# Splitting the first loads of an S5 kernel over two DMA queues

## The chip, the core and the metric

The kernel runs on one core of a Trainium2 chip. The metric is the device time of one execution in microseconds (us); the median of three executions is compared. The engines are TensorE (PE, matmuls; its weight loads are listed as PEld), VectorE (DVE), ScalarE (ACT), GpSimd (POOL) and SyncE (SP, which here only issues DMA transfers). Each engine runs its own instruction list in order; semaphores order them against one another.

## What is computed

The input x has shape (4, 2048, 512). A bidirectional S5 layer is followed by two post-layernorms and a ternary linear layer:

```
Lambda_bar = exp(Lam * Delta)            # Lam = -exp(log_real) + i*imag, Delta = exp(log_Delta)
Bu  = x @ B_bar.T                        # complex, P = 128 states
xs  = associative_scan(Lambda_bar, Bu)   # along the 2048 positions, forward and on x flipped
ys  = real(xs @ C_tilde.T) + D * x
y   = gelu(ys_fwd) + flip(gelu(ys_bwd))
x   = layernorm(x + y)
out = layernorm(x + x @ (ternary(W) * scale).T)
```

## The kernel before, in words

The 2048 positions of each of the 4 batches are cut in chunks of 512, so there are 16 chunks, each visited once for the forward and once for the backward direction: 32 "halves", numbered q = 0, 1, 2, ... For half q the tensor engine forms the input products B x (`u_products`), VectorE turns them by a table of sines and cosines (`rotate_in`), scans them, turns them back (`rotate_out`, which ends in the two instructions of L1194 and L1195 that write the states `st`), and the tensor engine multiplies the states by C (`y_products`). From step `LEAD` on the ternary layer runs beside it. Nothing is planned at run time: the order of instructions on each engine is the order of the Python loops, and semaphores hold the rest.

Only the very beginning is touched. SyncE issues these transfers in this order: the parameters `par` (3 KB, L371); the forward half of the B weights for row blocks 0 and 1 into `bt_raw` (256 KB, L374); x's first chunk for row blocks 0 and 1 (512 KB, L375); the same two for row blocks 2 and 3; the backward half of B (512 KB, L376); C, D, x's second chunk, the ternary weights, x's third chunk, and later chunks. `bt_raw` lies in the buffer `g`, x's first chunk in `x_b`, so the trace shows them as `g<-bt_dram` and `x_b<-x_dram`.

What depends on them:

- GpSimd waits for `par`, computes `exps` (L879), and VectorE's `tables_setup` (L1072 to L1107) starts its chain of small and 512-wide instructions from `exps`. It makes the phases of both directions and goes without another wait into `rotate_in(0)`, `scan(0)` and `rotate_out(0)`.
- The tensor engine runs `warm_up` (matmuls on a constant tile, L522 and L525; the second part also primes the `py` banks), then `u_products(0)` and `u_products(1)` on the raw fp32 x and B (L427; 16 rows in the trace for each of the two halves). Inside half 0 it waits for row blocks 0 and 1 first, later for row blocks 2 and 3.
- ScalarE rounds B to `bt_hi` (`weights_high`, L587) and makes the sines (`first_turn` L591, L592; `tables` L596, L597). From half 2 on the tensor engine works on parts: x_hi, x_lo, bt_hi, bt_lo (L437, L443); `bt_lo` and `x_lo` come from GpSimd (L934, L947).
- The product banks in PSUM are three: halves 0 and 3 share one, halves 1 and 4 another, half 2 has the third. So before half 3 `u_products` waits for the states of half 0:

```
o = in_banks_before(q)
if o is not None:
    pe.wait_ge(rotated, o + 1)
    if scan_of(o) and not beside(o):
        pe.wait_ge(st_ready, NUMBER[scan_of(o)] + 1)
```

ScalarE issues one DMA in the kernel before, the last half of the last store (L765).

Of the kernel before, what the change touches and what calls it, by code (L numbers as in the profile page):

```python
# [20 lines left out]
F_, B_ = 0, 1  # L21
# [3 lines left out]
ORDER = (0, 3, 1, 2)  # L25
# [127 lines left out]
def build(nc, x_d, bt_d, ct_d, wt_d, d_d, par_d, out_d):  # L153
# [5 lines left out]
    with ctx:  # L159
# [104 lines left out]
        par = sb("par", [6])  # L264
# [24 lines left out]
        def x_raw(i):  # L289
            return x_b[:, i, :, :] if i < 2 else x_a[:, :, :]  # L290
# [37 lines left out]
        @block.sync  # L328
        def _(sp):
            def load_for_visit(i, halves=range(2)):  # L330
                b, k = divmod(i, NK)
                for e in halves:
                    if i > 2:
                        sp.wait_ge(x_lo_ready, part(i - 1, e))
                    h = slice(2 * e, 2 * e + 2)
                    sp.dma_start(x_raw(i)[:, h, :], x_d[NK * b + ORDER[k], :, h, :])\
                      .then_inc(x_first[i][e] if i < 2 else xa_loaded[e], 16)

            def load_for_scan(n):
                b, c, _ = SCANNED[n]  # L340
                if n == 2:
                    sp.wait_ge(u_done, 2)
                if n == 3:
                    sp.wait_ge(x_lo_ready, part(1, 1))
                if n == OTHER:
                    sp.wait_ge(x_lo_ready, part(NB * NK - 1, 1))
                    sp.dma_start(xb_of(n), x_d[NK * b + c]).then_inc(xc_loaded, 16)
                    return
                if n == OTHER + 2:

                    sp.wait_ge(seeded, HB * (n - 3))
                elif n >= 2:
                    sp.wait_ge(seeded, HB * (n - 1))
                sp.dma_start(xb_of(n), x_d[NK * b + c]).then_inc(xb_loaded[n % 2], 16)

            def store(pair):
                f, half = divmod(pair, 2)
                b, c, _ = FEEDS[f]
                for k in range(2):
                    t = 2 * half + k  # L360
                    columns = slice(0, H)
                    if pair == PAIRS[END] and k == 1:

                        sp.wait_ge(last_ready, 1)
                        columns = slice(0, H // 2)
                    else:
                        sp.wait_ge(final_ready, 2 * pair + k + 1)
                    sp.dma_start(out_d[NK * b + c, P * t:P * t + P, columns], res[:, t, columns])\
                      .then_inc(stored[t], 16)

            sp.dma_start(par[:, :], par_d).then_inc(par_loaded, 16)  # L371
            for e in range(2):
                h = slice(2 * e, 2 * e + 2)
                sp.dma_start(bt_raw[:, h, 0:2, :], bt_d[:, h, 0:2, :]).then_inc(bt_loaded[e], 16)  # L374
                sp.dma_start(x_raw(0)[:, h, :], x_d[ORDER[0], :, h, :]).then_inc(x_first[0][e], 16)  # L375
            sp.dma_start(bt_raw[:, :, 2:4, :], bt_d[:, :, 2:4, :]).then_inc(bt_loaded[2], 16)  # L376
            sp.dma_start(ct_raw, ct_d).then_inc(out_weights_loaded, 16)
            sp.dma_start(d_sb[:, :, :], d_d).then_inc(out_weights_loaded, 16)
            load_for_visit(1)
            sp.dma_start(wt_raw, wt_d).then_inc(wt_loaded, 16)  # L380
            load_for_visit(2)
            load_for_visit(3)

            for q in range(END + 1):
                if scan_of(q) and q <= TAIL_AT and NUMBER[scan_of(q)] >= 2 and q - 1 not in BETWEEN:
                    load_for_scan(NUMBER[scan_of(q)])
                if scan_of(q + 1) and q >= TAIL_AT:
                    load_for_scan(NUMBER[scan_of(q + 1)])
                if q in BETWEEN:
                    load_for_visit(splits(q) + 1, (0,))  # L390
                    load_for_scan(NUMBER[scan_of(q + 1)])
                    load_for_visit(splits(q) + 1, (1,))
                elif splits(q) and splits(q) + 1 < NB * NK:
                    load_for_visit(splits(q) + 1)
                if q in PAIRS:
                    store(PAIRS[q])
            for t in range(TB):
                sp.wait_ge(stored[t], 16 * (len(FEEDS) + (t == TB - 1)))

        @block.tensor  # L400
        def _(pe):
            def u_products(q, blocks):
                i, d = divmod(q, 2)
                hi, lo = x_split(i)
                out = banks(in_banks(q))
                if blocks[0] == 0:
# [6 lines that stand above are left out]
                        if beside(q - 1):  # L413
                            pe.wait_ge(st_ready, NUMBER[scan_of(q - 1)] + 1)
                    if i == 1:
                        pe.wait_ge(bt_hi_ready, d + 1)
                for e in sorted({h // 2 for h in blocks}):
                    pair = (2 * e, 2 * e + 1)
                    if i == 0:
                        if d == F_:  # L420
                            pe.wait_ge(bt_loaded[e], 16)
                            pe.wait_ge(x_first[0][e], 16)
                        elif e == 0:
                            pe.wait_ge(bt_loaded[2], 16)
                        for h in pair:
                            for c in range(2):
                                mm = nc.tensor.matmul(out[:, c, :], bt_raw[:, h, 2 * d + c, :], x_raw(0)[:, h, :],  # L427
                                                      start=(h == 0), stop=(h == HB - 1))
                        continue
                    if d == F_:  # L430
                        pe.wait_ge(x_hi_ready, part(i, e))
                    if i == 1 and e == 0:
                        pe.wait_ge(bt_lo_ready, d + 1)
                    for h in pair:
                        for bt in (bt_hi, bt_lo):
                            for c in range(2):
                                nc.tensor.matmul(out[:, c, :], bt[:, h, 2 * d + c, :], hi[:, h, :],  # L437
                                                 start=(h == 0 and bt is bt_hi), stop=False)
                    if d == F_:
                        pe.wait_ge(x_lo_ready, part(i, e))  # L440
                    for h in pair:
                        for c in range(2):
                            mm = nc.tensor.matmul(out[:, c, :], bt_hi[:, h, 2 * d + c, :], lo[:, h, :],  # L443
                                                  start=False, stop=(h == HB - 1))
                    if d == B_ and e == 0:
                        mm.then_inc(x_used, 1)
                if blocks[-1] == HB - 1:
                    mm.then_inc(u_done, 1)
# [132 lines left out]
        @block.scalar  # L581
        def _(act):
            def weights_high(d):
                for arrived in bt_loaded[0:2] if d == F_ else bt_loaded[2:3]:
                    act.wait_ge(arrived, 16)
                c = slice(2 * d, 2 * d + 2)
                nc.scalar.activation(bt_hi[:, :, c, :], bt_raw[:, :, c, :], ACT.Copy).then_inc(bt_hi_ready, 1)  # L587

# [76 lines left out]
            def seed(n, h):  # L665
                d = SCANNED[n][2]
                k, e = h % 2, h // 2
                if k == 0:
                    if n < 2:
                        act.wait_ge(x_first[n][0], 16)  # L670
                        act.wait_ge(x_first[n][1], 16)
                    else:
                        xb_arrived(act, n)
                    if n == 0 and e == 0:
                        act.wait_ge(primed, 2)
                        act.wait_ge(out_weights_loaded, 32)
                    else:

                        act.wait_ge(gelu_ready, 2 * n + e)
                nc.scalar.activation(py[:, k, :], xb_of(n)[:, h, :], ACT.Identity,  # L680
                                     scale=d_sb[:, d, h:h + 1]).then_inc(seeded, 1)
# [76 lines left out]
            def store_last_half():  # L758
# [6 lines left out]
                nc.scalar.dma_start(out_d[NK * b + c, P * t:P * t + P, columns], res[:, t, columns])\  # L765
                  .then_inc(stored[t], 16)

            first_turn()
            weights_high(F_)
            weights_high(B_)  # L770
# [579 lines left out]
```

## Time and profile before

| what | value |
|---|---|
| median of three executions | 521.14 us (520.52 to 521.17) |
| the profiled execution, whole | 520.43 us |
| its span, first to last instruction | 518.6 us |
| outside the span (520.43 - 518.6) | 1.83 us |
| TensorE busy | 506.7 us (98%) |
| VectorE busy | 412.7 us (80%) |
| ScalarE busy | 410.2 us (79%) |
| GpSimd busy | 383.1 us (74%) |
| share of TensorE in the chain that ended last | 87% |

The profile has a page with the busy times, a chain of the work that ended last, and views by stretch, engine and instruction. Times in a view are counted from the start of the span. A row of the timeline gives start, duration, engine, line, operation, output and inputs; "xN" means N instructions merged in one row, and the bracket gives the idle time before it and what ended it. The program's name for the target stands left of the arrow.

### The profile page before, as it was taken

The numbers are of one execution on the slowest core, as the hardware profiler recorded it, in microseconds if no ns is written. First come the engines' busy times: TensorE is split into PE (matmuls) and PEld (weight loads), VectorE is DVE, ScalarE is ACT, GpSimd is POOL, SyncE is SP. The second block draws the span as 40 slices with busy tenths as digits, with TensorE's granted clock in tenths as the row PEclk, the third lists the DMA queues.
The fourth block names the chain that finished last, engine by engine and source line by source line (L and its number), as shares of the span: only waits on it lengthen the run. The fifth ranks groups of instructions, "written<-read, shape, count | busy, mean of one in ns | idle before, by whom it ended". The sixth has DMA issues, their size and how long they took to land.

```text
span 518.6 us, 7147 instructions
## 1 busy us (share of the span) xinstructions
PE 506.7 (98%) x2322; PEld 413.0 (80%) x2322; DVE 412.7 (80%) x680; ACT 410.2 (79%) x669; POOL 383.1 (74%) x267
## 2 busy tenths in 40 slices
PE   8999999999999999999999999999999999999995
PEld 5588887878888888888888888888888887777784
DVE  8999999976794887983799577987579488887586
ACT  3766497698888888888879888898888878888873
POOL 7999367578767586868857787686876756699974
PEclk9999999999999999999999999999999999999999
DMA  8425989564458476384467836476445658541223
GB/s 285 201 83 162 217 197 250 161 150 162 162 130 233 125 203 204 134 216 118 142 164 218 228 123 174 125 216 175 164 162 121 149 137 244 125 160 42 83 112 132
DMA packets 24581, 85.41 MB, mean 165 GB/s; under 512 B 2912, under 2 KB 4192, under 8 KB 20448
## 3 DMA queue, kind: packets, MB, share of 16 engines
q1 hardware_dynamic: 19792, 68.04, 38.3%
q0 software_dynamic: 4608, 16.78, 17.9%
q8 instruction: 19, 0.31, 0.2%
q14 instruction: 18, 0.15, 0.1%
q10 hardware_dynamic: 144, 0.13, 0.1%
HBM read 68.16 MB, written 16.78 MB: 164 GB/s over the span
## 4 chain that ended last, share of the span: by engine, by line
PE 87%; ACT 4%; POOL 4%; issue 2%; DMA 1%; DVE 1%; SPq 0%; DVEq 0%; POOLq 0%; ACTq 0%
PE pu L437 19%; PE py L463 10%; PE py L465 10%; PE py L473 10%; PE pu L443 9%; PE pf L513 8%; PE pf L508 8%; PE pf L495 4%; PE pu L427 3%; POOL st_lo L959 2%; PE pu L513 2%; POOL s_lo L983 1%; PE pu L508 1%; PE pf L437 1%; ACT g L705 1%
## 5 line engine op out<-in xcount | busy, mean ns | idle before, releaser
L463 PE MATMUL py<-st_hi,ct_hi 128*128 128x512 f32 x256 | 102.5, 400 | 3.1 <-ACT py L680 3.0
L998 POOL TENSOR_TENSOR g<-g 128x1024 f32<-128x1024 f32 x32 | 76.7, 2401 | 33.7 <-ACT g L705 33.7
L465 PE MATMUL py<-st_hi,ct_lo 128*128 128x512 f32 x256 | 99.9, 390 | 0.0
L1145 DVE TENSOR_TENSOR prod<-pu,tab 128x1024 f32<-128x1024 f32 x30 | 36.7, 1223 | 69.8 <-PE pu L443 68.6
L983 POOL TENSOR_TENSOR s_lo<-g,s_hi 128x1024 fp32r<-128x1024 f32 x32 | 76.8, 2400 | 17.3 <-ACT s_hi L726 17.3
L959 POOL TENSOR_TENSOR st_lo<-st,st_hi 128x1024 fp32r<-128x1024 f32 x32 | 77.0, 2405 | 14.9 <-ACT st_hi L646 14.9
L680 ACT ACTIVATE py<-x_b,d_sb 128x512 f32<-128x512 f32 x124 | 80.8, 684 | 5.2 <-ACT g L705 0.4
L705 ACT ACTIVATE g<-py 128x1024 f32<-128x1024 f32 x64 | 65.0, 1016 | 21.5 <-PE py L473 21.5
L473 PE MATMUL py<-st_lo,ct_hi 128*128 128x512 f32 x256 | 68.7, 390 | 0.4 <-POOL st_lo L959 0.4
L947 POOL TENSOR_TENSOR x_lo<-x_a,x_hi 128x1024 fp32r<-128x1024 f32 x24 | 58.0, 2418 | 11.8 <-ACT x_hi L640 11.8
L437 PE MATMUL pu<-x_hi,bt_hi 128*128 128x512 f32 x200 | 61.8, 390 | 0.0
L437 PE MATMUL pu<-x_hi,bt_lo 128*128 128x512 f32 x200 | 61.6, 389 | 0.0
L463 PEld LDWEIGHTS py<-st_hi,ct_hi 128*128 128x128 f32 x256 | 48.1, 188 | 15.1 <-issue 5.6
L1175 DVE TENSOR_TENSOR_SCAN pu<-rho,carry,pu 128x512 f32<-128x512 f32 x44 | 54.1, 1276 | 4.4 <-ACT pu L662 4.0
L473 PEld LDWEIGHTS py<-st_lo,ct_hi 128*128 128x128 f32 x256 | 48.0, 188 | 11.0 <-POOL st_lo L959 0.8
L513 PE MATMUL pf<-wc,s_lo 128*128 128x512 f32 x208 | 55.9, 390 | 0.3
L508 PE MATMUL pf<-wc,s_hi 128*128 128x512 f32 x208 | 55.7, 390 | 0.0
L465 PEld LDWEIGHTS py<-st_hi,ct_lo 128*128 128x128 f32 x256 | 48.2, 188 | 9.0
L443 PE MATMUL pu<-x_lo,bt_hi 128*128 128x512 f32 x200 | 53.6, 390 | 0.0
L993 POOL DMA_DIRECT2D g<-x_dram x32 | 29.2, 911 | 27.1 <-ACT g L705 26.9
L646 ACT ACTIVATE st_hi<-st 128x1024 fp32r<-128x1024 f32 x32 | 33.7, 1054 | 19.1 <-DVE st L1195 10.6
L513 PEld LDWEIGHTS pf<-wc,s_lo 128*128 128x128 f32 x208 | 38.9, 188 | 9.1 <-POOL s_lo L983 1.1
(175 smaller groups left out, 1031.6 us busy)
## 6 DMA issues: line engine op xcount, KB each, us to landing
x_b<-x_dram SPq DMA_DIRECT2D x29, 1024.0 KB, 5.7
g<-x_dram POOLq DMA_DIRECT2D x32, 512.0 KB, 7.6
out_dram<-res SPq DMA_DIRECT2D x63, 256.0 KB, 2.0
x_a<-x_dram SPq DMA_DIRECT2D x28, 512.0 KB, 4.6
x_b<-x_dram SPq DMA_DIRECT2D x4, 512.0 KB, 7.3
g<-ct_dram SPq DMA_DIRECT2D x1, 1024.0 KB, 8.2
g<-wt_dram SPq DMA_DIRECT2D x1, 1024.0 KB, 11.0
x_a<-x_dram SPq DMA_DIRECT2D x1, 1024.0 KB, 8.7
```

Of the source, the lines that this page charges most:

```text
L437: nc.tensor.matmul(out[:, c, :], bt[:, h, 2 * d + c, :], hi[:, h, :], start=(h == 0 and bt is bt_hi), stop=False)
L443: mm = nc.tensor.matmul(out[:, c, :], bt_hi[:, h, 2 * d + c, :], lo[:, h, :], start=False, stop=(h == HB - 1))
L463: nc.tensor.matmul(py[:, k, :], ct_hi[:, 2 * d + c, P * h:P * h + P], st_hi[:, c, :], start=False, stop=False, skip_group_check=True)
L465: mm = nc.tensor.matmul(py[:, k, :], ct_lo[:, 2 * d + c, P * h:P * h + P], st_hi[:, c, :], start=False, stop=False, skip_group_check=True)
L473: mm = nc.tensor.matmul(py[:, k, :], ct_hi[:, 2 * d + c, P * h:P * h + P], st_lo[:, c, :], start=False, stop=(c == 1), skip_group_check=True)
L508: nc.tensor.matmul(bank, s_hi[:, pair % 2, h, P * k:P * k + P], wc[:, h, :], start=False, stop=False, skip_group_check=True)
L513: mm = nc.tensor.matmul(bank, s_lo[:, pair % 2, h, P * k:P * k + P], wc[:, h, :], start=False, stop=(h == HB - 1), skip_group_check=True)
L680: nc.scalar.activation(py[:, k, :], xb_of(n)[:, h, :], ACT.Identity, scale=d_sb[:, d, h:h + 1]).then_inc(seeded, 1)
L705: nc.scalar.activation(dst, py[:, :, :], ACT.Gelu).then_inc(gelu_ready, 1)
L959: nc.gpsimd.tensor_tensor(st_lo[:, :, :], st[:, :, :], st_hi[:, :, :].bitcast(f32), ALU.subtract).then_inc(st_lo_ready, 1)
L983: nc.gpsimd.tensor_tensor(s_lo[:, pair % 2, :, :], g[:, G_SLOT[FEEDS[f][0:2]], :, W * e:W * e + W], s_hi[:, pair % 2, :, :].bitcast(f32), ...
L998: nc.gpsimd.tensor_tensor(total, total, g2[:, e, :, :], ALU.add).then_inc(added, 1)
```

## The change

The parameters and part of the first block are issued from ScalarE's queue, ahead of everything else on that engine. Of the first row-block pair, block 0 of B and of x comes from SyncE and block 1 from ScalarE; the second pair is not split, its B part comes from SyncE and its x part from ScalarE. The semaphores of the first pair then get two increments of 16, so its waits ask for 32.

```
-            sp.dma_start(par[:, :], par_d).then_inc(par_loaded, 16)
-            for e in range(2):
-                h = slice(2 * e, 2 * e + 2)
-                sp.dma_start(bt_raw[:, h, 0:2, :], bt_d[:, h, 0:2, :]).then_inc(bt_loaded[e], 16)
-                sp.dma_start(x_raw(0)[:, h, :], x_d[ORDER[0], :, h, :]).then_inc(x_first[0][e], 16)
+            sp.dma_start(bt_raw[:, 0, 0:2, :], bt_d[:, 0, 0:2, :]).then_inc(bt_loaded[0], 16)
+            sp.dma_start(x_raw(0)[:, 0, :], x_d[ORDER[0], :, 0, :]).then_inc(x_first[0][0], 16)
+            sp.dma_start(bt_raw[:, 2:4, 0:2, :], bt_d[:, 2:4, 0:2, :]).then_inc(bt_loaded[1], 16)
             sp.dma_start(bt_raw[:, :, 2:4, :], bt_d[:, :, 2:4, :]).then_inc(bt_loaded[2], 16)
...
-                            pe.wait_ge(bt_loaded[e], 16)
-                            pe.wait_ge(x_first[0][e], 16)
+                            pe.wait_ge(bt_loaded[e], 16 * (2 - e))
+                            pe.wait_ge(x_first[0][e], 16 * (2 - e))
...
-                for arrived in bt_loaded[0:2] if d == F_ else bt_loaded[2:3]:
-                    act.wait_ge(arrived, 16)
+                if d == F_:
+                    act.wait_ge(bt_loaded[0], 32)
+                    act.wait_ge(bt_loaded[1], 16)
+                else:
+                    act.wait_ge(bt_loaded[2], 16)
...
-                        act.wait_ge(x_first[n][0], 16)
+                        act.wait_ge(x_first[n][0], 16 * (2 - n))
...
+            nc.scalar.dma_start(par[:, :], par_d).then_inc(par_loaded, 16)
+            nc.scalar.dma_start(bt_raw[:, 1, 0:2, :], bt_d[:, 1, 0:2, :]).then_inc(bt_loaded[0], 16)
+            nc.scalar.dma_start(x_raw(0)[:, 1, :], x_d[ORDER[0], :, 1, :]).then_inc(x_first[0][0], 16)
+            nc.scalar.dma_start(x_raw(0)[:, 2:4, :], x_d[ORDER[0], :, 2:4, :]).then_inc(x_first[0][1], 16)
             first_turn()
             weights_high(F_)
```

## Rows read from the trace of the kernel before

**Rows 1.** Busy time of each engine by stretch (us), with granted clock and DMA.
```profile
0.00:7.00 7.00, 5.05 (x29) 4.89 (x29) 5.09 (x18) 1.58 (x3) 4.06 (x19) 1.00 0.65 176
7.00:21.00 14.00, 14.00 (x33) 6.34 (x34) 13.45 (x22) 7.61 (x11) 12.52 (x19) 1.00 0.89 362
21.00:26.41 5.41, 5.41 (x24) 4.16 (x23) 5.24 (x6) 5.41 (x8) 5.41 (x4) 1.00 0.00 0
26.41:78.60 52.19, 52.18 (x231) 42.91 (x230) 51.08 (x56) 34.33 (x43) 39.00 (x23) 1.00 0.64 166
```

**Rows 2.** Timeline of the tensor engine, 0 to 28 us: start, duration, instruction.
```profile
3.72 2.33 PE L525 MATMUL py<-over_h 128*128 128x128 f32 x16
7.00 13.97 PE L427 MATMUL pu<-x_b,g 128*128 128x512 f32 x32 [0.94 <-DMA x_b<-x_dram]
20.40 1.03 PE L437 MATMUL pf<-x_hi,bt_hi 128*128 128x512 f32 x2
22.66 1.07 PE L443 MATMUL pf<-x_lo,bt_hi 128*128 128x512 f32 x4
23.57 0.62 PE L437 MATMUL pf<-x_hi,bt_hi 128*128 128x512 f32 x2
25.39 1.07 PE L443 MATMUL pf<-x_lo,bt_hi 128*128 128x512 f32 x4
26.41 0.70 PE L437 MATMUL pu<-x_hi,bt_hi 128*128 128x512 f32 x2
```

**Rows 3.** Timeline of VectorE, 2 to 27 us.
```profile
2.70 0.43 DVE L1076 COPY st<-st 128x512 f32<-128x512 f32 x1
3.60 0.16 DVE L1078 SCALAR_TENSOR_TENSOR pairs<-exps 128x2 f32<-128x2 f32 x1 [0.47 <-POOL exps L879]
...
16.55 1.20 DVE L1145 TENSOR_TENSOR prod<-pu,tab 128x1024 f32<-128x1024 f32 x1
...
25.63 0.68 DVE L1195 TENSOR_TENSOR st<-prod,pu 128x512 f32<-128x512 f32 x1
```

**Rows 4.** Timeline of SyncE's DMA issues, 0 to 4 us.
```profile
0.74 0.39 SPq L371 DMA_DIRECT2D par<-par_dram  x1
1.19 0.42 SPq L374 DMA_DIRECT2D g<-bt_dram  x1
1.66 0.47 SPq L375 DMA_DIRECT2D x_b<-x_dram  x1
2.65 0.47 SPq L375 DMA_DIRECT2D x_b<-x_dram  x1
3.15 0.65 SPq L376 DMA_DIRECT2D g<-bt_dram  x1
```

**Rows 5.** Timeline of GpSimd, 2 to 24 us.
```profile
2.43 1.04 POOL L879 TENSOR_TENSOR exps<-e_const,par 128x4 f32<-128x4 f32 x1 [1.23 <-DMA par<-par_dram]
16.71 2.38 POOL L934 TENSOR_TENSOR bt_lo<-g,bt_hi 128x1024 fp32r<-128x1024 f32 x1 [0.36 <-DVE g L1107]
19.04 4.73 POOL L947 TENSOR_TENSOR x_lo<-x_b,x_hi 128x1024 fp32r<-128x1024 f32 x2
```

**Rows 6.** Timeline of ScalarE: its start, its second table load, its DMA issue.
```profile
0.75 1.28 ACT L591 ACT_TABLE_LOAD   x1 [0.75 <-PEq L1343]
5.58 0.20 ACT L591 ACTIVATE first_sin<-first_phase 128x2 f32<-128x2 f32 x1 [3.55 <-DVE first_phase L1092]
...
40.39 1.06 ACT L612 ACTIVATE ct_hi<-g 128x1024 fp32r<-128x1024 f32 x1 [4.03 <-POOL g L952]
41.47 1.28 ACT L705 ACT_TABLE_LOAD   x1
43.02 1.03 ACT L705 ACTIVATE g<-py 128x1024 f32<-128x1024 f32 x1 [0.27 <-PE py L473]
...
516.32 0.37 ACTq L765 DMA_DIRECT2D out_dram<-res  x1
```

**Rows 7.** DMA packets in the stretches 1.5 to 2.0 and 2.5 to 3.0 us.
```profile
DMA packets 141, 0.00 MB, mean 6 GB/s; under 512 B 141, under 2 KB 141, under 8 KB 141
...
DMA packets 149, 0.15 MB, mean 303 GB/s; under 512 B 1, under 2 KB 149, under 8 KB 149
```

**Rows 8.** DMA issues by target: count, KB each, median us from issue to landing.
```profile
par<-par_dram SPq DMA_DIRECT2D x1, 3.0 KB, 1.6
g<-bt_dram SPq DMA_DIRECT2D x1, 512.0 KB, 7.0
out_dram<-res SPq DMA_DIRECT2D x1, 128.0 KB, 1.7
out_dram<-res ACTq DMA_DIRECT2D x1, 128.0 KB, 1.8
```

## The prediction

> **What bounds the kernel now.** I first read the busy times by stretch [rows 1]. From 7.00 us on the tensor engine is never idle: 14.00 of 14.00 us, 5.41 of 5.41, 52.18 of 52.19. All its early idle time lies before 7.00 us, where it is busy for 5.05 us. The granted clock is 1.00 in all four stretches, the upper of the two levels (2.4 GHz). VectorE is nearly as full: 13.45 of 14.00 us and 51.08 of 52.19. So two engines run side by side without a gap, and the question at each meeting point is which of them comes last.
>
> Next the tensor engine's timeline [rows 2]. Warm-up ends at 3.72 + 2.33 = 6.05 us; the first real matmul (L427) starts at 7.00, after 0.94 us of waiting for x's first blocks. That wait is what the change can reach on this engine: at most 0.94 us, however early the data land. Halves 0 and 1 then take until half 2 starts at 20.40, and half 2 until half 3 starts at 26.41. Between the two row-block pairs of half 2 the step from L443 to the next L437 is 23.57 - 22.66 = 0.91 us. The last L443 of half 2 starts at 25.39, so half 3 was due at 25.39 + 0.91 = 26.30 and started at 26.41: a wait of 0.11 us. The view puts no idle time there since the modelled ends of matmuls overlap; one finds the wait by comparing steps.
>
> What is it? Half 3 reuses half 0's bank and may not start before VectorE has written the states of half 0. That is L1195, from 25.63 to 26.31 [rows 3], 0.10 us before the matmul at 26.41. So at half 3 VectorE comes last, and the tensor engine has 0.11 us to spare, no more. A semaphore that is set and seen costs about such a 0.1 us.
>
> Then VectorE's timeline upstream [rows 3]. It waits once, 0.47 us before 3.60, for `exps`; from there to 26.31 there is no other stall, and it never waits for x or B. Its first use of a product is at 16.55, while half 0's product is ready halfway through the L427 block, at about 7.00 + 13.97 / 2 = 13.99 us [rows 2]: 2.56 us to spare. `exps` is GpSimd's (2.43, lasting 1.04), and that one waits 1.23 us for `par` [rows 5]. So the chain to half 3 runs: `par` lands, `exps`, VectorE's tables, half 0's states, half 3. Its head is the 3 KB transfer, not the 768 KB.
>
> **The change part by part.**
>
> *First pair in quarters from two queues.* SP's issues take 0.39 to 0.47 us each, one after another [rows 4], so x's first pair is issued third, at 1.66. After the change SP issues B's block 0 at about 0.74 and x's block 0 at about 1.2, and ScalarE, after `par`, its own two at about 1.2 and 1.6. The last quarter is issued about when x's pair was, the others up to 0.46 us earlier. The first matmul will start between 6.06 (end of warm-up) and 7.00; I take 6.5, the middle. The gain at this place is 0 to 0.94 us.
>
> *Where that gain goes.* Suppose the tensor engine starts 0.94 us earlier, the most it can. Half 2 then comes at 19.46. It needs `bt_lo`, done at 16.71 + 2.38 = 19.09; the first x_lo, done at 19.04 + 4.73 / 2 = 21.41, at 21.72; the second, done at 23.77, at 24.45 [rows 2, 5]. None of them stops it. Half 3 is due at 25.36 and waits for VectorE's states until 26.31, seen at 26.41 as before. The 0.94 us saved at the start is given back as a wait of 0.94 + 0.11 = 1.05 us at half 3. Net: 0. With a start at 6.5 the wait is 0.61 us. A stall of 0.94 us before 7.00 left the clock at 1.00 in the stretch behind it [rows 1], so I charge nothing for the clock.
>
> *`par` from ScalarE.* This is the only edit on the chain that sets the end. Issue: ScalarE's first instruction stands at 0.75, SP's first issue at 0.74 [rows 4, 6], so 0.01 us. The queue: stores of 128 KB landed 1.7 us after issue from SP and 1.8 from ScalarE [rows 8], so the queue is about 0.1 us slower at most. Company: before, `par` was alone; its 141 packets went through from 1.5 to 2.0 us [rows 7]. Now B's block 0, 128 packets of 1 KB, is issued from SP in the same moment. The engines needed 0.5 us for 149 such packets [rows 7], so going through all of block 0 first would cost 128 / 149 x 0.5 = 0.43 us. Between 0 and 0.43 + 0.1 + 0.01 = 0.54 us I take 0.2, below the middle, since `par` is no later in its own queue than block 0 is in SP's. All of it passes: `exps`, VectorE and half 3 have no cover, and from 26.41 to 78.60 the tensor engine has no idle time to absorb it [rows 1].
>
> The Trainium skill (DMA: Bandwidth & Descriptors, section "Queues, rings and completion order") says that a DMA engine takes turns between the queues, and that a completion is written only after all earlier writes of that engine, across its queues. By that, `par`'s signal can be held up by block 0's data although it is in another queue; the sum would go by the upper end, +0.54 in place of +0.2 us. No row of before has two queues loading at once near the start, so the trace leaves this open.
>
> *Four DMA issues ahead of ScalarE's work.* At 0.37 us for one [rows 6], or 0.47 by SP's longest [rows 4], they take 1.5 to 1.9 us; with the table load of 1.28 us ScalarE is ready at 3.5 to 3.9 us, and its first ACTIVATE was not due before 5.58 [rows 6]. Hidden by VectorE's small chain with 1.7 us to spare; without that cover it would cost the 1.5 to 1.9 us.
>
> *The second pair and the rest.* SP loses two issues ahead of the backward B and all later loads, so these are issued about 1 us earlier; total bytes are the same. Backward B landed at 3.15 + 7.0 = 10.15 us [rows 4, 8] and is first multiplied at 13.99, so this is covered. x's second pair moves to ScalarE's fourth place and is needed half of half 0 (3.5 us) after the first matmul. Both at nothing; price if late: rival 3. The raised wait counts (32) add no instruction.
>
> **The sum.** Profiled time 520.43 us; first matmul -0.5, wait at half 3 +0.5, `par` +0.2: 520.63 us. The three unprofiled runs have a median of 521.14, that is 0.71 above this execution, so against the median I predict 521.14 + 0.2 = 521.3 us.
>
> **Rivals.**
>
> 1. *The gain gets through (faster).* For this VectorE would have to come earlier too. `par` landing sooner would do it: VectorE's own copy ends at 2.70 + 0.43 = 3.13, so it could begin up to 0.47 us earlier [rows 3], and with a start at 6.06 the tensor engine could follow. For it speaks that GpSimd idles 1.23 us for `par` [rows 5]; against it that `par` already goes first and alone. Price -0.47: 520.7 us. Should half 3's wait not be on VectorE at all, the whole 0.94 us would pass: 520.2 us. Neither exceeds 0.2% (1.04 us, about what a measurement of this kernel can tell from no change); for that both would have to hold or a later wait fall away. Chance 0.16, of which 0.06 beyond 0.2%.
>
> 2. *`par` comes much later (slower).* The trace puts the table load of L591 at 0.75 as ScalarE's first act [rows 6]. If it stays ahead of the new DMA issues, `par` is issued 1.28 us later; the tables, half 3 and the end shift by 1.28 + 0.2 us: 522.6 us. It decides from 1.04 us of delay on. For it: the load ran 4.8 us before its ACTIVATE and didn't share that one's wait. Against it: the second load, at 41.47, came behind L612 in ScalarE's order and only ahead of its own ACTIVATE's wait. The Trainium skill (ScalarE: Activation LUTs, section on the table-load gate) says that the compiler places the load right before the ACTIVATE that needs it, which fits the second load and would put the first one behind the four issues. Chance 0.14, of which 0.12 beyond 0.2%.
>
> 3. *The first matmul comes later, not earlier.* The second pair's loads now run beside the first's in the other queue. x's second pair was issued at 2.65 [rows 4] with 768 KB ahead of it; if all of it now mixes with the first pair, twice the bytes must pass. From 2.0 us to the first start at 7.00 the chip moved about 1.2 MB (176 GB/s x 7 us, [rows 1]); 1.57 MB, the rest at 362 GB/s, are through at 7.0 + 0.37 / 0.36 = 8.0 us. The tensor engine has 0.11 us to spare, so +0.9: 522.0 us, just within 0.2%. Against it: in each queue the first pair's quarters stand first. Chance 0.06, of which 0.02 beyond 0.2%.
>
> **How the numbers follow.** Forecast (start earlier, given back at half 3, `par` 0 to 0.54 late): chance 0.64, 521.3 us, own range 521.0 to 521.7 before the scatter of the runs, which is 520.52 to 521.17 for the kernel before. Faster by over 0.2%: 0.06; slower: 0.12 + 0.02 = 0.14; within: 0.80. For 8 in 10 the range takes in rival 1 as far as its full 0.94 us (520.2) and most of rival 2 (522.4).
>
> **What will show it.** Right: L427 starts between 6.06 and 7.0; `exps` starts at 2.4 to 3.0; VectorE still without a gap from there; half 3's first matmul 0.1 us behind L1195, now after visible idle time; ScalarE's table load behind four issues. Every later stamp of the tensor engine is shifted by what `exps` is shifted. Wrong, if half 3 starts earlier than 26.3, if `exps` starts after 3.5, or if the first matmul starts after 7.1.

## The result, and the profile after

The changed kernel takes 521.57 us in the median of 20 runs (521.40 to 522.43), the kernel before 520.66 us (520.38 to 521.22): a ratio of 1.0017, 95% interval 1.0011 to 1.0023, that is 0.9 us slower and within the 0.2% named in the prediction. The profiled execution of the changed kernel took 522.38 us (span 520.5). It belongs to a small upper group, 4 of the 20 runs at 522.25 to 522.43; the other 16 lie at 521.40 to 521.61. So what its trace shows is the larger form of the loss; the other 16 runs have no trace.

Busy time by stretch in the changed kernel (columns as in [rows 1]; the third row covers only the last 2 us before half 3 starts):

```profile
0.00:7.00 7.00, 4.98 (x28) 4.79 (x28) 3.42 (x11) 1.28 (x1) 2.65 (x13) 1.00 0.70 177
7.00:21.00 14.00, 13.60 (x32) 6.02 (x32) 13.27 (x27) 5.89 (x10) 12.03 (x25) 1.00 0.89 361
26.30:28.32 2.02, 1.03 (x6) 0.56 (x4) 1.88 (x3) 2.02 (x4) 2.02 (x2) 1.00 0.00 0
```

VectorE's busy time before 7 us fell from 5.09 to 3.42 us [rows 1]: it started late. The tensor engine now has a hole of 0.99 us just ahead of half 3 (1.03 of 2.02 us busy). The DMA engines moved no more in the first 7 us than before, 177 GB/s against 176. The clock is 1.00 everywhere, so no time is lost to it.

Timeline of the changed kernel, the rows that answer to [rows 2 to 6]:

```profile
0.74 0.39 SPq L372 DMA_DIRECT2D g<-bt_dram  x1
0.76 0.41 ACTq L771 DMA_DIRECT2D par<-par_dram  x1
1.67 0.45 ACTq L773 DMA_DIRECT2D x_b<-x_dram  x1
2.65 1.28 ACT L594 ACT_TABLE_LOAD   x1 [2.65 <-issue]
4.34 1.02 POOL L886 TENSOR_TENSOR exps<-e_const,par 128x4 f32<-128x4 f32 x1 [3.13 <-DMA par<-par_dram]
5.48 0.16 DVE L1085 SCALAR_TENSOR_TENSOR pairs<-exps 128x2 f32<-128x2 f32 x1 [2.35 <-POOL exps L886]
...
7.40 13.97 PE L427 MATMUL pu<-x_b,g 128*128 128x512 f32 x32 [1.42 <-DMA x_b<-x_dram]
23.40 1.20 PE L443 MATMUL pf<-x_lo,bt_hi 128*128 128x512 f32 x4 [0.21 <-POOL x_lo L954]
27.54 0.68 DVE L1202 TENSOR_TENSOR st<-prod,pu 128x512 f32<-128x512 f32 x1
28.32 0.70 PE L437 MATMUL pu<-x_hi,bt_hi 128*128 128x512 f32 x2 [0.99 <-DVE st L1202]
```

One number runs through these rows. `exps` starts at 4.34 instead of 2.43 [rows 5]: +1.91. The last write of half 0's states starts at 27.54 instead of 25.63 [rows 3]: +1.91. Half 3 starts at 28.32 instead of 26.41 [rows 2]: +1.91. The span grew by 1.9. `par` is issued at 0.76, where it was issued at 0.74 before, and lands late:

```profile
par<-par_dram ACTq DMA_DIRECT2D x1, 3.0 KB, 3.5
```

3.5 us in place of 1.6 [rows 8]. The first matmul is not earlier either, but 0.40 us later.

### The profile page after: what moved, and what is told of

It reads as the page before. It is cut to its first block, busy times and chain, and to the rows that moved or that the text cites. A ratio compares the mean times of both kernels' runs of the same rounds, so it can differ in the third digit from the quotient of the medians.

```text
span 520.5 us, 7149 instructions
## 1 busy us (share of the span) xinstructions
PE 507.0 (97%) x2322; PEld 413.1 (79%) x2322; DVE 412.7 (79%) x680; ACT 409.9 (79%) x669; POOL 383.1 (74%) x267
## 4 chain that ended last, share of the span: by engine, by line
PE 83%; DVE 5%; POOL 4%; ACT 4%; issue 2%; DMA 1%; DVEq 0%; POOLq 0%; ACTq 0%
PE pu L437 19%; PE py L463 10%; PE py L465 10%; PE py L473 10%; PE pu L443 9%; PE pf L513 8%; PE pf L508 8%; PE pf L495 4%; POOL st_lo L966 2%; PE pu L513 2%; POOL s_lo L990 1%; PE pu L508 1%; ACT g L708 1%; ACT st_hi L649 1%; PE pf L437 1%
```

## The experiments

All eight kernels in one table, with the two kernels of the case. Times are of one execution of each, the profiled one, read from the timelines; the states' end is the end of their second instruction, half 3 its first matmul.

| kernel | exps starts | first matmul | states' end | half 3 | span | span - half 3 |
|---|---|---|---|---|---|---|
| before | 2.43 | 7.00 | 26.31 | 26.41 | 518.6 | 492.2 |
| after | 4.34 | 7.40 | 28.22 | 28.32 | 520.5 | 492.2 |
| par first on SyncE | 3.06 | 8.21 | 26.94 | 27.50 | 519.7 | 492.2 |
| only par moved | 3.85 | 6.58 | 27.70 | 27.81 | 520.0 | 492.2 |
| par alone | 2.43 | 7.94 | 26.34 | 27.20 | 519.4 | 492.2 |
| par with a quarter | 3.37 | 8.64 | 27.23 | 27.93 | 520.1 | 492.2 |
| blocks, one queue | 2.42 | 6.44 | 26.32 | 26.43 | 518.6 | 492.2 |
| after, shorter chain | 4.02 | 6.90 | 25.61 | 26.53 | 518.7 | 492.2 |
| blocks and shorter chain | 2.43 | 6.57 | 24.06 | 25.77 | 517.9 | 492.1 |
| before, shorter chain | 2.45 | 7.92 | 24.92 | 27.21 | 519.3 | 492.1 |

The last column is the main finding: from half 3 on, every variant takes the same 492.1 to 492.2 us. All that these edits do to the span, they do to the start of half 3, and it passes one to one. The time has a part outside the span as well: over all runs it is 1.9 us in most of these kernels and 2.1 us in the three with the shorter chain, which lose 0.2 us there; why is not known.

**par first on SyncE.** The changed kernel with this edit:

```
+            sp.dma_start(par[:, :], par_d).then_inc(par_loaded, 16)
             sp.dma_start(bt_raw[:, 0, 0:2, :], bt_d[:, 0, 0:2, :]).then_inc(bt_loaded[0], 16)
...
-            nc.scalar.dma_start(par[:, :], par_d).then_inc(par_loaded, 16)
```

> The changed kernel, but with the 3 KB of parameters issued first from SyncE again, one place ahead of the first quarter of B; all else stays split over the two queues. Theory A (the loss is par's late landing and nothing else): par lands about 1.6 us after its issue, GpSimd's exps starts at 2.4 to 2.6 us, half 3 starts at about 26.4, the time is that of the kernel before within 0.2 us, whether the first matmul starts at 6.5 or at 7.1. Theory B (the split loads themselves cost something, since the first matmul came at 7.40 and not at 7.00): the first matmul starts after 7.2 and the time stays 0.3 us or more above the kernel before.

521.41 us against 520.86, ratio 1.0013 (1.0004 to 1.0022). Theory A fell, since `par` did not land in time. What theory B names came about (a first matmul after 7.2, 0.55 us above the kernel before), but not shown to come from the split. The rows of this kernel:

```profile
3.06 1.02 POOL L886 TENSOR_TENSOR exps<-e_const,par 128x4 f32<-128x4 f32 x1 [1.86 <-DMA par<-par_dram]
8.21 13.97 PE L428 MATMUL pu<-x_b,g 128*128 128x512 f32 x32 [1.07 <-DMA x_b<-x_dram]
...
x_b<-x_dram ACTq DMA_DIRECT2D x1, 256.0 KB, 4.8
x_b<-x_dram SPq DMA_DIRECT2D x1, 256.0 KB, 6.4
```

`par` is still 0.63 us late, though first in its own queue. The states end at 26.94, so this alone would put half 3 at about 27.04. But the first matmul comes at 8.21, and half 3 starts only at 27.50, without a wait for the states: here the tensor engine is last, by its late start. That the split makes the start late is not shown: with the loads of the kernel before, one kernel started at 7.92, and with the loads of the changed kernel, one started at 6.90 (both with the shorter chain, see the table). x's quarter on SyncE was issued at 1.66, when x's whole pair was issued before [rows 4]; half the bytes landed 6.4 us later instead of 5.2.

**Only par moved.** The kernel before with this edit:

```
-            sp.dma_start(par[:, :], par_d).then_inc(par_loaded, 16)
...
+            nc.scalar.dma_start(par[:, :], par_d).then_inc(par_loaded, 16)
             first_turn()
```

> The kernel before with par alone moved to ScalarE's queue; B and x stay whole and on SyncE. Theory A (par is delayed by being in another queue than the traffic it starts together with): exps starts 1 to 2 us later than 2.43 and the time rises by 0.9 us as in the changed kernel. Theory B (it is the second quarter pair on ScalarE's own queue, or the finer pieces, that delay it): exps starts before 2.8 and the time is that of the kernel before within 0.3 us.

521.81 us against 520.86, ratio 1.0016 (1.0008 to 1.0025), the whole loss of the change from this edit alone. `par` lands after 3.0 us. The first matmul is early (6.58) and has no wait for loads: SyncE has one transfer less to issue, so x's first pair is issued at 1.24 and not at 1.66. The gain is given back, as these rows of its timeline show. Theory A held.

```profile
1.24 0.45 SPq L374 DMA_DIRECT2D x_b<-x_dram  x1
3.85 1.02 POOL L879 TENSOR_TENSOR exps<-e_const,par 128x4 f32<-128x4 f32 x1 [2.64 <-DMA par<-par_dram]
6.58 13.97 PE L426 MATMUL pu<-x_b,g 128*128 128x512 f32 x32
27.81 0.69 PE L436 MATMUL pu<-x_hi,bt_hi 128*128 128x512 f32 x2 [0.99 <-DVE st L1195]
```

**par alone, and par with a quarter.** The changed kernel; in the first, both queues wait for `par` before any other load, in the second SyncE issues B's first quarter before it waits:

```
             nc.scalar.dma_start(par[:, :], par_d).then_inc(par_loaded, 16)
+            act.wait_ge(par_loaded, 16)
...
+            sp.wait_ge(par_loaded, 16)          # second kernel: one line further down
             sp.dma_start(bt_raw[:, 0, 0:2, :], bt_d[:, 0, 0:2, :]).then_inc(bt_loaded[0], 16)
```

> The changed kernel, but both queues wait for par's landing before they issue anything else, so that par from ScalarE is alone on the DMA engines; the loads come about 1.7 us later and so does the first matmul. Theory A (company delays par): par lands 1.5 to 1.9 us after its issue, exps starts at 2.4 to 2.7. Theory B (ScalarE's queue itself is slow at its first use): par lands 2.5 us or more after its issue although nothing else is moving.

> As the kernel in which par is alone, but the first quarter of B (128 KB) is issued from SyncE at once beside par; all other loads wait for par. The prediction priced this company at 0.43 us at most. Theory A (128 KB in the other queue is enough): par lands 2.5 us or more after its issue. Theory B (it is x's quarters and the rest, issued within the next us, that hold par up): par lands less than 2.1 us after its issue.

DMA issues of the two kernels, par alone first:

```profile
par<-par_dram ACTq DMA_DIRECT2D x1, 3.0 KB, 1.6
```

```profile
g<-bt_dram SPq DMA_DIRECT2D x1, 128.0 KB, 2.4
par<-par_dram ACTq DMA_DIRECT2D x1, 3.0 KB, 2.5
```

Alone, `par` lands from ScalarE's queue in the same 1.6 us as from SyncE's [rows 8], and `exps` starts at 2.43: the queue is not slow. Beside 128 KB in the other queue it takes 2.5 us, a tenth of a microsecond longer than those 128 KB themselves. So theory A held in both: company delays it, and 128 KB is enough for 0.9 us, twice what I had priced. What no run separates is the second queue from the start at the same moment: in every kernel where `par` lands in 1.6 us, the next load is issued at least 0.44 us after it, and in every kernel where it is late, another load is issued within 0.02 us of it. One run each: 521.29 and 522.03 us; both are bound by their late first matmul (7.94 and 8.64).

**Blocks on one queue.** The kernel before, the first pair cut in two on SyncE, the second block with semaphores of its own:

```
+            for h, b_sem, x_sem in ((slice(0, 1), bt_loaded[0], x_first[0][0]), (slice(1, 2), bt_block_1, x_block_1),
+                                    (slice(2, 4), bt_loaded[1], x_first[0][1])):
+                sp.dma_start(bt_raw[:, h, 0:2, :], bt_d[:, h, 0:2, :]).then_inc(b_sem, 16)
+                sp.dma_start(x_raw(0)[:, h, :], x_d[ORDER[0], :, h, :]).then_inc(x_sem, 16)
...
+                            if d == F_ and h == 1:
+                                pe.wait_ge(bt_block_1, 16)
+                                pe.wait_ge(x_block_1, 16)
```

> The kernel before, all loads on SyncE with par first, but the first pair cut in two: B and x of row block 0, then of row block 1, each waited for by itself. The first matmul then needs 384 KB and not 768 KB. Theory A (what the tensor engine gains at its start is given back at half 3, which waits for VectorE's states): the first matmul starts at 6.1 to 6.6 instead of 7.00, half 3 starts at 26.4 after a visible wait, the time is that of the kernel before within 0.2 us. Theory B (the start is worth its gain): the time falls by what the first matmul gains, 0.4 to 0.9 us.

520.53 us against 520.83, ratio 0.9995 (0.9986 to 1.0004): no change that can be told. The rows:

```profile
6.44 1.06 PE L431 MATMUL pu<-x_b,g 128*128 128x512 f32 x2
...
26.43 0.70 PE L441 MATMUL pu<-x_hi,bt_hi 128*128 128x512 f32 x2 [0.58 <-DVE st L1201]
```

The first matmul is 0.56 us earlier, and half 3 starts at 26.43 after a wait of 0.58 us, where it started at 26.41 before: theory A, the gain is given back in this execution. Over the runs there may be a small gain. The 11 runs lie within 0.18 us (520.47 to 520.65), those of the kernel before in the same comparison within 0.90 us (520.41 to 521.31), and 21 of these 33 lie above all 11. With the start 0.5 us ahead, a late landing would no longer reach half 3; that the upper runs of the kernel before are those with a late first matmul fits this, but was not seen directly.

**A shorter VectorE chain: after, before, and with the blocks.** For each direction the two VectorE instructions that fold the phase go to ScalarE:

```
-                    link(V.tensor_scalar(ph, ph, PI_DOWN, -PI_DOWN, ALU.min, ALU.max))
-                    link(V.scalar_tensor_tensor(out=q, in0=ph, scalar=-1.0, in1=ph, op0=ALU.mult, op1=ALU.max))
-                    V.tensor_scalar(q, q, float(np.pi / 2), None, ALU.subtract).then_inc(phase_ready, 1)
+                    V.tensor_scalar(ph, ph, PI_DOWN, -PI_DOWN, ALU.min, ALU.max).then_inc(phase_ready, 1)
...
+                nc.scalar.activation(phase[:, d, 1, :], phase[:, d, 0, :], ACT.Abs).then_inc(folded, 1)
                 nc.scalar.activation(tab[:, d, 1, :], phase[:, d, 0, :], ACT.Sin)
+                nc.scalar.activation(tab[:, d, 0, :], phase[:, d, 1, :], ACT.Sin, scale=-1.0,
+                                     bias=half_pi[:, 0:1]).then_inc(sincos_ready, 1)
```

> The changed kernel, but VectorE's chain is made 2.2 us shorter: for each direction the two instructions that fold the phase (absolute value, minus pi/2; 0.71 + 0.43 us) move to ScalarE as one ACTIVATE and a bias. par stays late. Theory A (the loss is VectorE's states coming late at half 3): half 0's states are ready about 2.2 us earlier than in the changed kernel, half 3 starts when the tensor engine is due, 19.3 us after the first matmul, and the time is the kernel before plus 0.2 to 0.6 us in place of plus 0.9. Theory B (late par also holds GpSimd's and ScalarE's parts, which bound): the time stays 0.9 us above the kernel before.

520.99 us against 520.83, ratio 1.0006 (0.9997 to 1.0015). With `exps` still at 4.02 the loss is down to 0.16 us, not told from none, and by the spans nothing is left of it (median 518.9 us against 519.0). Theory A held in the main: the late `par` costs through VectorE's chain. Its row for half 3 shows something that the prediction had missed:

```profile
23.98 2.41 POOL L948 TENSOR_TENSOR bt_lo<-g,bt_hi 128x1024 fp32r<-128x1024 f32 x1
26.53 0.71 PE L439 MATMUL pu<-x_hi,bt_hi 128*128 128x512 f32 x2 [0.20 <-POOL bt_lo L948]
```

Half 3 also needs the low part of the backward B from GpSimd, here done at 26.39. It waits 0.35 us for it: due at 25.27 + 0.91 = 26.18, started at 26.53. This is the late `par` too, by way of GpSimd: its first `bt_lo` starts at 16.94 here and at 15.39 in the next kernel, where `par` is early, so 1.55 us later with an `exps` 1.57 us later. A part of theory B holds.

> The kernel before with the shorter VectorE chain alone. Theory A (the tensor engine is 0.11 us behind VectorE at half 3): half 0's states are ready at about 24.1, half 3 starts at 26.3, the time falls by 0.1 us, which is not told from no change. Theory B (VectorE is the bound of the early stage): the time falls by 0.5 us or more.

521.17 us against 520.83, ratio 1.0008 (0.9999 to 1.0017). The states were ready at 24.92, half 3 started at 27.21 without a wait, 19.29 us after a first matmul that came at 7.92. So the time did not fall by 0.5 us, as theory B has it. That the shorter chain alone can bring no more than 0.11 us with a start at 7.00 follows from the trace before, where half 3 was due at 26.30, and not from this run. Theory A's number missed too, since the first matmul, with the loads of the kernel before, came 0.92 us later than in that kernel's trace. Why it came late in this kernel, all of whose 11 runs lie above 520.7 us, I can't say.

> Both together on the kernel before: row blocks cut finer on one queue, and VectorE's chain 2.2 us shorter. Theory A (start and VectorE's chain bound half 3 jointly): the first matmul starts at 6.1 to 6.6, half 3 follows 19.3 us later at 25.4 to 25.9 without a wait, and the time is 0.5 to 1.0 us below the kernel before. Theory B (the next bound is right behind: GpSimd's low parts at half 2, or ScalarE's later table load): the gain is below 0.2 us.

520.05 us against 520.83, ratio 0.9987 (0.9978 to 0.9996): 0.8 us by the medians (0.13% by the ratio) below the kernel before, the one version that beats both kernels of this case. The rows:

```profile
6.57 13.90 PE L433 MATMUL pu<-x_b,g 128*128 128x512 f32 x32
23.38 0.68 DVE L1206 TENSOR_TENSOR st<-prod,pu 128x512 f32<-128x512 f32 x1
25.77 0.61 PE L443 MATMUL pu<-x_hi,bt_hi 128*128 128x512 f32 x2
```

Half 3 follows the first matmul by 19.20 us with no wait. Neither edit alone brought anything that can be told; together they do, as in the trace before both engines were at half 3 within 0.11 us of each other.

## Why the prediction was right, and where it was off

The forecast was no change within 0.2%, 521.3 us in a range of 520.2 to 522.4; measured are 521.57 us and +0.9 us. It held with little to spare and in part by luck: two of its own signs of being wrong are there (`exps` after 3.5: 4.34; first matmul after 7.1: 7.40), and the execution traced, 522.38 us against 520.43, is 0.37% longer. By its steps:

- *`par` is the head of the chain that sets the end.* Right, and the step that carries the case: `exps`, states, half 3 and span all moved by 1.91 us in the trace after, and half 3 to the end took 492.1 to 492.2 us in all ten kernels.
- *The gain at the start is given back at half 3.* Right in mechanism (0.56 us won, 0.58 us waited in the block kernel; only `par` moved: 6.58 and a wait of 0.99 us). My list of what half 3 needs was short by one: GpSimd's backward `bt_lo`. With VectorE relieved it was next. And in the trace after half 2 did wait for `x_lo`, 0.21 us, since the late `par` holds GpSimd as well; this is hidden in the longer wait at half 3.
- *First matmul at about 6.5.* Wrong in the trace after: 7.40, and 8.21 with `par` on SyncE. But it came at 6.90 in the changed kernel with the shorter chain, which has the same loads, so one trace does not settle it. The direction is that of rival 3 (priced at +0.9 us); that the second pair's loads mix with the first's, as it has it, no run shows. The lower bound of 6.06 was not firm either: the second part of the warm-up takes 2.33 us in [rows 2], but 2.9 to 3.0 us in the three kernels whose first matmul follows it without a wait for loads (6.44, 6.57, 6.58). In the trace after the 0.40 us are hidden behind VectorE's later states; in the kernel with `par` on SyncE the late start decides.
- *`par` from ScalarE: +0.2 us, at most 0.54.* The mis-sized term. It measured +1.9 us in the trace after, +0.9 beside one 128 KB quarter, +1.4 with only `par` moved. Issue (0.76) and queue (1.6 us alone) were as assumed; the company was not. I priced it as if block 0 passed at the rate of the 1 KB packets of one queue [rows 7], and `par` at most behind it. This is the stretch from 2.0 to 2.5 us of the kernel with one quarter, by queue (q1 is SyncE's, q10 ScalarE's; packets, MB, share of 16 engines):

```profile
DMA packets 163, 0.08 MB, mean 161 GB/s; under 512 B 86, under 2 KB 163, under 8 KB 163
...
q1 hardware_dynamic: 84, 0.08, 59.1%
q10 hardware_dynamic: 79, 0.00, 8.7%
```

  The packets of both queues pass side by side, 84 and 79. A 1 KB packet takes 0.5 x 16 x 0.591 / 84 = 0.06 us of an engine, no more than in [rows 7] (0.5 x 16 x 1.103 / 149 = 0.06, with the DMA share of 1.10 there). Yet `par`'s 144 packets go through from 1.9 to 2.9 us, where alone they took from 1.7 to 2.1. So 0.9 us of delay come without any slow packet. In the changed kernel a slow stretch comes on top, here from 2.5 to 3.0 us:

```profile
DMA packets 72, 0.06 MB, mean 114 GB/s; under 512 B 38, under 2 KB 51, under 8 KB 72
...
q1 hardware_dynamic: 39, 0.06, 106.3%
q10 hardware_dynamic: 33, 0.00, 3.6%
```

  SyncE's 39 packets, about half of them larger than 1 KB, took 0.5 x 16 x 1.063 / 39 = 0.22 us of an engine each, and `par`'s last packets passed only at about 3.8 us. Two queues are not what makes packets slow. The kernel before with the shorter chain loads from SyncE alone and has such a stretch too, from 3.0 to 3.5 us, when its `par` had long landed:

```profile
DMA packets 73, 0.09 MB, mean 184 GB/s; under 512 B 16, under 2 KB 62, under 8 KB 73
...
q1 hardware_dynamic: 73, 0.09, 198.2%
```

  That is 0.5 x 16 x 1.982 / 73 = 0.22 us each. So `par` shares its way from its first packet on, and in the changed kernel its longer way also reaches into a slow stretch. That much the packets show; where the slow stretch comes from, and why sharing costs 0.9 us, is open.
- *The Trainium skill on completions* (DMA: Bandwidth & Descriptors, section "Queues, rings and completion order"): that a completion waits for all earlier writes of its engine across queues was said to speak for the upper end. The kernel with one quarter agrees in sign, `par` (2.5 us) landing 0.1 us after the quarter's 2.4. But most of its delay lies ahead of the completion: `par`'s last packet passes there at 2.9 us, 0.8 us later than alone, of 0.9 us in all.
- *ScalarE's four issues are hidden.* Right: the table load stands at 2.65, done at 3.93, its ACTIVATE was due at 7.50. Rival 2 is out in its mechanism: the load ran behind the four issues, as the Trainium skill (ScalarE: Activation LUTs, section on the table-load gate) would have it; the delay that the rival priced came from another cause.
- *The sum.* 521.3 came close to 521.57 by two errors that nearly cancel, which is luck. The base was too high: 521.14 was a median of three, and 20 runs of the kernel before have 520.66. The one term was too small: +0.2, where the two medians differ by 0.91 us. That they do not differ by 1.9 has its reason in the execution traced, which is of the upper group: time less half 3 is 522.38 - 28.32 = 494.06 us, so the median of 521.57 stands for a half 3 at about 27.5, +1.1 on [rows 2] and not +1.9.

## What to carry to other kernels

Find the head of the chain before moving loads: here 3 KB of parameters, not 768 KB of operands, and every load that started together with that transfer delayed it. A second queue added no bytes per second at the start (177 against 176 GB/s over 7 us). Cutting the first operands finer on one queue, in the order of use, gave a first matmul at 6.44 and 6.57. But the same loads can differ as much between two kernels (7.00 and 7.92 with those of the kernel before, 7.40 and 6.90 with those of the changed kernel), so one trace of each says little on which order of loads is best. Where two engines meet within a tenth of a microsecond, speeding up one of them alone brought nothing here that could be told; change both, and check for a third right behind.

## What the runs showed of the hardware that was not expected

- A 3 KB load issued from ScalarE lands in 1.6 us alone and in 2.5, 3.0 and 3.5 us beside 128 KB, beside the whole stream of SyncE, and beside loads on both queues. Issued from SyncE beside loads from ScalarE it took 2.3 us.
- In the first microseconds there are stretches in which a packet takes 0.22 us of an engine instead of 0.06 us, with two queues loading (changed kernel, 2.5 to 3.0 us) and with one (kernel before with the shorter chain, 3.0 to 3.5 us). Two queues starting together need not be slow: in the kernel with `par` alone, 83 and 42 packets took 0.06 and 0.05 us each from 3.5 to 4.0 us.
- A 256 KB quarter of x took 6.4 us to land with `par` first on SyncE, where a pair of 512 KB had taken 5.2 us in the kernel before; in the changed kernel it took 4.7 us.
- The landing of the first operands varies from kernel to kernel with the same loads: first matmul at 7.00 and at 7.92 us.
- Most warm-up matmuls take either 0.42 or 0.27 us, though the granted clock is 1.00 in all stretches. When the one gives way to the other differs from kernel to kernel: the second part of the warm-up takes 2.26 us in the trace after and 3.52 us with `par` alone.
